# One block for expert layer and attention, first heads spread by ACT and DVE, fewer waits, float32r and turned logits

### What is the reference?

```python
x = x + 0.5 * ffn(layernorm(x))      # 1024 tokens of 256 features
x = x + attention(layernorm(x))      # 4 sequences of 256
x = x + 0.5 * ffn(layernorm(x))      # the same weights again

def ffn(x):            # 64 experts, best 6 per token, 32 places each, hidden 176
    scores = softmax(x @ gate_w.T)
    topk_w, topk_i = top_k(scores, 6)
    ...                # the first 32 tokens of each expert, in order of tokens
    y = (silu(buf @ w_gate) * (buf @ w_up)) @ w_down
    return combine(y, topk_w) + (silu(x @ sw_gate) * (x @ sw_up)) @ sw_down

def attention(x):      # 32 heads of 8 features, causal
    q, k, v = x @ Wq.T, x @ Wk.T, x @ Wv.T
    q, k = rope(q), rope(k)
    scores = q @ k.T * scale + bias[diag]      # bias in a band of 128
    m = maximum(max(scores), off)
    p = exp(scores - m)
    out = p @ v / (sum(p) + exp(off - m))
    return out @ Wo.T
```

### Which lines change?

- The first expert layer and attention share one block, so the barrier between them goes. The clearing of the semaphores moves into the second octet of heads.
- The projection and all rotations move into attention's program. DVE rotates tiles 0 to 6 ahead of the first pair and tile 7 between pairs 1 and 3. The deviations are computed earlier.
- The first two quads are spread by ACT (high parts) and DVE (low parts), instead of by POOL, and PE turns the first quad between two tiles of the projection.
- ACT copies the values from PSUM straight to their final place, where it went through another buffer before.
- DVE writes the quotient straight to the attention output, where POOL copied it before. The exponential works in place, and waits that others imply are left out.
- The heads are turned as float32r.
- In both expert layers the logits are computed turned, with 512 columns, and then transposed back.

The diff, cut to its core:

```diff
+PADDED_PARTS = ((slice(0, 2), slice(2, 4)), (slice(0, 4, 2), slice(1, 4, 2)))
+
+
+def head_rows(m, o, j, tile, which):
+
+    rows = roped_qk(m)[:, j // 2 * 2 + tile, which, bass.ds(o * 64 + j % 2 * 32, 32)]
+    return rows.rearrange("p (g d) -> p g d", g=4).unsqueeze(2).to_broadcast([P, 4, 2, HD])
+
+
+def first_highs(act, m, j, high):
+
+    for tile in range(2):
+        for which, (highs, _) in enumerate(PADDED_PARTS):
+            act.copy(m.qk_pad[:, j, tile, which, :, highs, :], head_rows(m, 0, j, tile, which)).then_inc(high, 1)
+
+
+def first_lows(vec, m, j, high, staged):
+
+    vec.wait_ge(high, 4 * j + 4)
+    for tile in range(2):
+        for which, (highs, lows) in enumerate(PADDED_PARTS):
+            to = m.qk_pad[:, j, tile, which, :, :, :]
+            vec.tensor_tensor(to[:, :, lows, :], head_rows(m, 0, j, tile, which),
+                              to[:, :, highs, :].bitcast(F32), ALU.subtract).then_inc(staged, 1)
...
     def take(t):
         act.wait_ge(qkv_psum, t + 1)
         act.copy(raw_qk(m, t), m.bank[4 + t % 2][:, :]).then_inc(qkv_copied, 1)
-        act.copy(raw_v(m, t), m.bank[t % 2][:, 0:DM]).then_inc(qkv_copied, 1)
-
-    for t in range(NT):
+        act.copy(v[:, t, :, 0:HD], v_bank(m, t)[:, 0:DM].rearrange("p (h d) -> p h d", d=HD)).then_inc(qkv_copied, 1)
+
+    def deviation(t):
         act.wait_ge(s.var_ready, t + 1)
         act.activation(m.std[:, t:t + 1], m.var_eps[:, t:t + 1], ACT.Sqrt).then_inc(s.std_ready, 1)
-        if t >= 1:
-            turn(t - 1)
-    turn(NT - 1)
+
+    deviation(0)
+    for t in range(NT):
+        for ahead in ((1,), (2,), (3,), (4, 5), (6, 7), (), (), ())[t]:
+            deviation(ahead)
+        turn(t)
+        beside(t)
...
         pe.wait_ge(s.xnT_act, t + 1)
+        if t == NT - 1:
+            beside()
...
+        if t == 4:
+            pe.wait_ge(x_ready, 4)
         for c in range(KC):
-            ins = pe.matmul(m.bank[t % 2][:, 0:DM], m.xnT[:, c, rows], w_qkv[:, c, 2 * DM:3 * DM],
+            ins = pe.matmul(v_bank(m, t)[:, 0:DM], m.xnT[:, c, rows], w_qkv[:, c, 2 * DM:3 * DM],
...
-            if first:
-                pool.wait_ge(qk_ready, 2)
-                for j in range(2):
-                    spread_heads(pool, m, 0, j, high_ready, 4 * j + 4, staged)
...
-            act.wait_ge(logits_psum, 1)
-            act.copy(logits[:, :, 0:E], logits_bank[:, :].rearrange("p (t e) -> p t e", e=E)).then_inc(logits_sb, 1)
+            for half in range(2):
+                act.wait_ge(turned_logits_psum, half + 1)
+                act.copy(logitsT[:, half * 512:half * 512 + 512], bank[4 + half][0:E, :]).then_inc(turned_logits_sb, 1)
+            for half in range(2):
+                act.wait_ge(logits_psum, half + 1)
+                act.copy(logits[:, 4 * half:4 * half + 4, 0:E],
+                         logits_banks[half][:, 0:4 * E].rearrange("p (t e) -> p t e", e=E))\
+                   .then_inc(logits_sb, 1)
...
-            for t in range(NT):
+            for half in range(2):
+                if first:
+                    pe.wait_ge(s.xnT_act, 2 * half + 2)
                 for c in range(KC):
-                    ins = pe.matmul(logits_bank[:, t * E:t * E + E], m.xnT[:, c, t * P:t * P + P], m.gate[:, c, :],
+                    ins = pe.matmul(bank[4 + half][0:E, :], m.gate[:, c, :], m.xnT[:, c, half * 512:half * 512 + 512],
                                     start=(c == 0), stop=(c == KC - 1))
-            ins.then_inc(logits_psum, 1)
+                ins.then_inc(turned_logits_psum, 1)
+            for half in range(2):
+                pe.wait_ge(turned_logits_sb, half + 1)
+                for t in range(4 * half, 4 * half + 4):
+                    ins = pe.transpose(logits_banks[half][:, t % 4 * E:t % 4 * E + E], logitsT[:, t * P:t * P + P], m.ident[0:E, 0:E])
+                ins.then_inc(logits_psum, 1)
...
-        neg_scores = w_qkv.rearrange("p c n -> p (c n)").rearrange("p (k j) -> p k j", k=4)
         neg_max = sb("neg_max", [P, 8, 2])
-        probs = sb("probs", [P, 8, P + S])
+        at = NT * 2 * DM + 2 * S
+        work = m.scratch[:, at:at + 8 * (P + S)].rearrange("p (k j) -> p k j", k=8)
...
-            sp.wait_ge(qk_ready, NT - EARLY)
-            sp.wait_ge(v_ready, B)
+            sp.wait_ge(qk_ready, NT)
...
-
-            def store(o, j):
-                pool.wait_ge(quad_out, o * 8 + (j + 1))
-                pool.tensor_copy(attn[:, j // 2 * 2:j // 2 * 2 + 2, bass.ds(o * 64 + j % 2 * 32, 32)],
-                                 heads_out[:, j % 2, :, :]).then_inc(attn_stored, 1)
...
-                wait_count(act, s_psum, quad * 2 - 2)
...
-                wait_count(act, turned_psum, quad - 1)
...
-                wait_count(act, pv_psum, i * 2 + (p // 2 - 1))
...
-                wait_count(act, pT_psum, n * 2 - 6)
                 for k in (2 * p, 2 * p + 1):
                     act.wait_ge(scored, i * 16 + (2 * k + 2))
-                    act.activation(probs[:, k, 0:P], neg_scores[:, k % 4, 0:P], ACT.Exp,
+                    act.activation(work[:, k, 0:P], work[:, k, 0:P], ACT.Exp,
                                    bias=neg_max[:, k, 0:1], scale=-1.0).then_inc(exp_done, 1)
...
+            def beside(t):
+                if t in (5, 6):
+                    act.wait_ge(qk_ready, 2)
+                    first_highs(act, m, t - 5, first_high)
+                if t == 4:
+                    act.activation(off_exp[:, 0, 0, 0:1], m.zeros[:, 0:1], ACT.Exp)
+
+            project_tiles_scalar(act, m, v, norm, qkv_psum, qkv_copied, beside)
             take_qkT(0, 0)
...
-                wait_count(vec, pv_psum, i * 2 + (p // 2 - 1))
...
-                vec.wait_ge(off_ready, quad + 1)
...
-                vec.wait_ge(attn_stored, max(1, quad))
-                vec.tensor_tensor(heads_out[:, q2, :, :].rearrange("p t (g d) -> p t g d", d=HD),
+                o, j = quad // 8, quad % 8
+                columns = slice(o * 64 + j % 2 * 32, o * 64 + j % 2 * 32 + 32)
+                vec.tensor_tensor(attn[:, j // 2 * 2:j // 2 * 2 + 2, columns].rearrange("p t (g d) -> p t g d", d=HD),
                                   sums[:, :, :, 0:HD],
...
-                vec.wait_ge(bias_loaded[o % 2], 16 * (P // COPIES) * (o // 2 + 1))
+                if i % B == 0 and p == 0:
+                    vec.wait_ge(bias_loaded[o % 2], 16 * (P // COPIES) * (o // 2 + 1))
                 vec.wait_ge(s_psum, n + 1)
-                wait_count(vec, exp_done, n * 4 - 4)
-
...
+                if n - 2 >= 0:
+                    take_probsT(i, p - 2)
                 if p % 2 == 1:
                     q2 = p // 2
+                    if i * 2 + (q2 - 2) >= 0:
+                        finish_quad(i * 2 + (q2 - 2), q2)
                     vec.wait_ge(scored, n * 4 + 4)
-                    wait_count(vec, off_ready, i * 2 + (q2 - 1))
...
+            vec.wait_ge(attention_loaded, 16 * 5)
+            rotate(0)
+            norm_tile_scale(vec, m, norm, NT - 1)
+            vec.tensor_scalar(neg_offset[:, :], m.offset[:, :], -1.0, None, ALU.mult).then_inc(neg_off_ready, 1)
+            for t in range(1, NT - 2):
+                rotate(t)
+                add(t - 1)
+            first_lows(vec, m, 0, first_high, first_staged)
+            add(NT - 3)
+            rotate(NT - 2)
+            first_lows(vec, m, 1, first_high, first_staged)
+            add(NT - 2)
             vec.wait_ge(neg_off_ready, 1)
-            by_pairs(pair)
+            pair(0, 0, 0)
+            pair(0, 1, 0)
+            rotate(NT - 1)
+            pair(0, 2, 0)
+            add(NT - 1)
+            pair(0, 3, 0)
+            for i in range(1, NQUAD // 2):
+                for p in range(4):
+                    pair(i, p, i // B)
...
-                        ins = pe.transpose(qk_bank[:, at:at + P],
-                                           qk_pad[:, q2, tile, which, :, :, :].rearrange("p g x d -> p (g x d)"),
-                                           m.ident[:, :])
+                        ins = pe.transpose(qk_bank[:, at:at + P].bitcast(F32R),
+                                           m.qk_pad[:, q2, tile, which, :, :, :].rearrange("p g x d -> p (g x d)"),
+                                           m.ident_r[:, :])
...
-                wait_count(pe, outT_ready, quad)
...
+            def beside():
+                pe.wait_ge(first_staged, 4)
+                turn_heads(0, 0)
+
+            project_tiles_tensor(pe, m, norm, attention_loaded, sums_added, qkv_psum, qkv_copied, beside)
+            pe.wait_ge(first_staged, 8)
             turn_heads(1, 1)
+            pe.wait_ge(qkv_copied, 2 * NT)
...
-            pe.wait_ge(attn_stored, NQUAD + 1)
+            pe.wait_ge(quad_out, NQUAD)
...
+        self.ident_r = sb("ident_r", [P, P], F32R)
+        self.qk_pad = sb("qk_pad", [P, 2, 2, 2, 4, 4, HD], F32R)
...
```

(88 more changed lines are left out.)

58 lines of the change are left out of this document (26 added, 32 removed).

### What did one profiled run look like?

How to read it: one execution, slowest core, us unless ns; L and a number is a source line. 1 busy time by engine, 2 the same in 40 slices (tenths; PEclk the granted TensorE clock), 3 DMA queues, 4 the chain that set the end, 5 groups by cost and what they waited for, 6 DMA issues and landing times. The chain is left out here.

```text
span 496.3 us, 10426 instructions
## 1 busy us (share of the span) xinstructions
PE 438.8 (88%) x3456; PEld 279.4 (56%) x3456; DVE 298.2 (60%) x1135; ACT 222.9 (45%) x590; POOL 150.3 (30%) x402
## 2 busy tenths in 40 slices
PE   3999899999979739999989899986789979999996
PEld 1735366565656427666665666655564526565655
DVE  6283324444463856899999999994818323344443
ACT  6220111111135458899999999984532010111110
POOL 2002524343000652545445455420000332444400
PEclk9999999999988955999999999998969999999999
DMA  8999589999790029705006000000060716999962
GB/s 264 374 365 366 165 301 384 339 344 332 212 134 0 0 74 366 263 13 76 1 3 86 3 3 1 3 1 1 1 230 30 228 52 250 351 338 349 352 199 87
DMA packets 27641, 86.06 MB, mean 173 GB/s; under 512 B 6723, under 2 KB 16580, under 8 KB 23492
## 3 DMA queue, kind: packets, MB, share of 16 engines
q1 hardware_dynamic: 20288, 78.03, 48.7%
q0 software_dynamic: 2560, 4.21, 2.9%
q10 hardware_dynamic: 4740, 3.15, 2.1%
HBM read 80.92 MB, written 4.46 MB: 172 GB/s over the span
## 5 line engine op out<-in xcount | busy, mean ns | idle before, releaser
L436 POOL DMA_INDIRECT ff_xg<-rows,ff_gather_index x32 | 32.5, 1016 | 160.3 <-DVE ff_gather_index L585 83.4
L1076 PE MATMUL bank<-ident,at_probs 128*128 128x128 f32 x384 | 69.0, 293 | 13.3 <-ACT at_probsT L933 8.2
L759 PE MATMUL bank<-ff_y,ff_select 128*128 128x256 f32 x512 | 75.1, 291 | 0.0
L508 ACT ACTIVATE ff_y<-bank,ff_slot_weight 128x256 fp32r<-128x256 f32 x32 | 15.2, 474 | 114.2 <-PE bank L748 114.2
L759 PEld LDWEIGHTS bank<-ff_y,ff_select 128*128 128x128 f32 x512 | 64.6, 190 | 2.3 <-issue 1.1
L944 ACT ACTIVATE at_probs<-scratch,at_neg_max 128x256 f32<-128x256 f32 x128 | 63.1, 493 | 0.0
L1076 PEld LDWEIGHTS bank<-ident,at_probs 128*128 128x128 f32 x384 | 41.9, 146 | 35.8 <-ACT at_probs L944 14.4
L1006 DVE CUSTOM_DVE_ANT_0 scratch<-bank,spare,at_neg_offset 128x256 f32<-128x256 f32 x128 | 61.4, 480 | 0.1
L942 ACT ACTIVATE at_probs<-scratch,at_neg_max 128x128 f32<-128x128 f32 x128 | 50.2, 393 | 11.7 <-PE bank L1076 7.5
L615 DVE TENSOR_TENSOR ff_h<-bank,ff_gsilu 128x176 f32<-128x176 f32 x32 | 10.9, 342 | 69.3 <-ACT ff_gsilu L500 69.3
L1004 DVE CUSTOM_DVE_ANT_0 scratch<-bank,spare,at_neg_offset 128x128 f32<-128x128 f32 x128 | 44.7, 349 | 11.2 <-issue 9.3
(11 more groups left out here) (132 smaller groups left out, 711.2 us busy)
## 6 DMA issues: line engine op xcount, KB each, us to landing
w_gu<-in_w_gu SPq DMA_DIRECT2D x24, 1408.0 KB, 13.7
w_lo<-in_w_lo SPq DMA_DIRECT2D x24, 512.0 KB, 14.3
spare<-in_w_gu SPq DMA_DIRECT2D x4, 1408.0 KB, 11.7
scratch<-in_w_gu SPq DMA_DIRECT2D x4, 1408.0 KB, 11.1
w_hi<-in_w_hi SPq DMA_DIRECT2D x24, 192.0 KB, 15.9
spare<-bias_rows_dram SPq DMA_DIRECT2D x32, 128.0 KB, 5.1
rows<-xn ACTq DMA_DIRECT2D x2, 1024.0 KB, 18.5
spare<-in_w_lo SPq DMA_DIRECT2D x4, 512.0 KB, 12.9
```

The costliest lines, as they stand in the source:

```text
L436: pool.indirect_dma_start(out=xg[:, n % AHEAD, :], out_offset=None, in_=w.rows, in_offset=bass.IndirectOffsetOnAxis(ap=gather_index[:, n:n ...
L759: ins = pe.matmul(sums(t), select[:, n % 2, t * P:t * P + P], y[:, n % 2, part, :], start=False, stop=(n == NC - 1), skip_group_check=True)
L1076: ins = pe.transpose(probs_banks[a][:, j * P:j * P + P], probs[:, (2 * p + a) % 8, j * P:j * P + P], m.ident[:, :])
```

### How fast was the old version?

| | |
|---|---|
| time, median of 3 runs | 495.95 us (495.44 to 497.11) |
| profiled execution, its own time | 498.06 us |
| its span in the profile | 496.3 us |
| PE busy | 438.8 us (88%) |
| DVE busy | 298.2 us (60%) |
| ACT busy | 222.9 us (45%) |
| POOL busy | 150.3 us (30%) |

### What was predicted before the run?

The prediction took ACT and DVE, busy 84.69 and 83.89 of 90 us, to limit the steady rounds. Its terms, 6 (seam) + 3 (clock) + 3.4 (rounds and store) + 2 (logits) = 14.4 us, gave 481.5 us, range 475 to 488.

### Did it help?

Run time went down by 3.2%.

The changed kernel takes 480.16 us (median of 4 runs, 479.22 to 480.47) against 495.92 us for the kernel before on the same chip (495.44 to 497.11). The ratio is 0.9676, with a 95% interval of 0.9654 to 0.9697: 15.8 us, or 3.2%, faster. The profiled spans are 477.4 and 496.3 us.

A forecast was written before the change was run, and what follows sets the result against it.

The forecast's parts named there:

- The seam: Between first expert layer and attention: scoring starts near 175, 7 us earlier; displaced rotation costs 2, table load leaves; net 6 us.
- ACT and DVE spread the first heads while PE still projects: End of the projection: heads spread before it ends, at about 171; 1 to 2 us added for spreading, no separate gain.
- The table load: Start of attention: the load of 1.28 us leaves the start, counted within the net 6 us.
- The rounds: Attention's steady rounds: fewer waits and cheaper head turns win at most some 6% of 155 us; 3 us taken.
- the store that leaves the tail: End of attention: the store no longer in the tail, 0.4 us.
- The clock: Early attention, 186 to 200 us: without PE's long idle most of the stretch stays fast; 3 of 5 us won.
- The turned logits: Both expert layers: second half of the chain overlaps and the clock should rise earlier; 1 us won in each.
- The way to a slower time: Attention: clock low for 35 us loses 12 more, turned logits cost 2 each; about 499 us; chance of slower 0.03.

### Why was the prediction right in its total and wrong in its terms?

The forecast was 481.5 us and the time is 480.16, inside the range of 475 to 488. The total came out by errors that offset each other. The main cause of the 15.8 us is the place where expert layer and attention meet, followed by the thinned waits; the turned logits are third. In the traces, from the first sum of the first expert layer (DVE adds the layer's output to x) to the first scoring it takes 33.24 us instead of 41.50 (8.3 us less), attention itself takes 153.97 us instead of 160.05 (6.1 us less), and the second expert layer 3.8 us less. The traces differ by 18.9 us and the medians by 15.8, so such stage figures add up to more than the change is worth.

**The seam.** The prediction had scoring start 7 us earlier, at 175; it starts at 175.16 instead of 182.35. Of the reasons that it gave, the first was that ACT and DVE spread the first heads while PE still projects. That step failed: with POOL spreading them in the changed kernel, all turned after the projection, the kernel took 479.07 us and scoring came no later (32.39 us after the first sum against 33.24). The prediction left out the order of the standard deviations: computed early, they let DVE rotate each tile as it is projected, with gaps between the tiles. With the deviations late and POOL spreading, the kernel took 483.11 us and scoring came 4.7 us later, because POOL's copies were held up until DVE's rotations ended and PE waited for them (3.76 and 1.20 us). So early deviations made POOL fast enough. Whether ACT and DVE as spreaders would have done the same with late deviations was not run.

What that late kernel still gains over the one before is 4.4 us: it has no barrier, the values need no second copy (2.19 us of ACT between the copies of the first two quads, before), and DVE no longer rotates two tiles (3.75 us) in front of the first scoring. The prediction had named the last two, but not the barrier. The three were not separated; in the trace of before, 2.98 us lie between POOL's last spread (end at 175.52) and PE's first turn in the new block (178.50). The table load, which the prediction also counted here, ran at 182.80, behind the first scoring, and so has no part in the 8.3 us.

**The rounds.** The prediction took 3 us for fewer waits and cheaper head turns. The period per quad (four heads of one sequence) went from 4.744 us to 4.581, and with all thinned waits back it was 4.738 again and the kernel took 486.82 us. So the waits alone are worth 0.157 us per quad, about 5 us over 31 periods: the term was mis-sized, too small. The float32r turns are worth nothing that shows: with float32 turns the kernel took 479.94 us at a period of 4.577. The vanished store, the in-place exponential and DVE's other order leave together no more than the 0.006 us between 4.738 and 4.744. In this loop waits that others imply cost time although nothing waited for was late: DVE's five are two thirds of the effect (period 4.684 with them alone back, 482.77 us), and ACT's four and PE's one, which were not separated, the rest. For the store that leaves the tail the prediction took 0.4 us; in the traces PE waited 1.05 us behind attention for POOL's last copy before, and 0.76 us for DVE's quotient after, 0.3 us less.

**The clock.** The prediction counted 3 of 5 us. The low clock (0.50) lasted from about 175 to 199 us before and about 177 to 187 after. The stretch from first scoring to DVE's subtraction for the fourth quad shrank from 20.42 to 19.87 us, although it now holds tile 7's rotation of some 2 us and no longer the table load of 1.28; so what the clock gave back there is about 1.3 us (0.55 + 2 - 1.28), and somewhat more if a part of the table load was hidden. This is an estimate from these rows, and no run separated it; it is less than the 3. Where PE turned the outputs behind attention, the clock was 1.00 after and 0.62 before, and the 16 turns took 1.97 instead of 3.48 us, most of the 1.80 us of that stage. That isn't shown to be the change's doing: the kernel with POOL spreading has the same instructions there, a clock of 0.64 and 5.73 us instead of 4.20. No term of the prediction had it.

**The turned logits.** The prediction gave them 1 us in each expert layer, with the clock rising earlier as a reason. The reason held in the second layer and the size failed in both. The second layer gained 3.8 us (144.07 us to the end instead of 147.90, and 147.83 with the logits as before). The clock rose while the turned logits ran (granted clock 0.51, then 0.99) and not behind them, so that the four records of the shared matmuls that follow took 1.98 us instead of 3.73, and the search for each expert's tokens came 2.2 us earlier; a second fall of the clock, to 0.75, which both kernels with upright logits had and none with turned ones, makes up the rest. The first layer gained nothing in this trace: its index was ready at 36.7 instead of 40.1 us, but the gather waited until 39.7 us for the rows to land in DRAM, and PE, which had run dry, did its first chunk at the low pace (2.60 us instead of 1.42). That too varies: in the one kernel with turned logits whose clock held there (POOL spreading), the first layer's first sum came at 138.25 us, 2.6 us sooner than before. With the logits as before in both layers the kernel took 483.28 us, 3.1 us more.

**The way to a slower time.** It was a low clock deep into attention, for 35 us. The low stretch was 10 us.

**What stays open.** The first sum of the first expert layer lies between 138.25 and 143.84 us in kernels with the same code up to there. That spread of 5.6 us is as large as several of the effects, and is why the stages above were compared from event to event. 5.0 us of it are already there when the first chunk's output is weighted (58.38 to 63.41 us), and the clock between 50 and 60 us goes with it: 1.00 in the earliest, 0.72 in the latest. The kernel with the shortest wait of PE for the first gathered rows (1.02 us) kept its clock. What makes that wait longer or shorter was not tried.

### What carries over to other kernels?

When three engines are each 90% busy or more in one loop, count waits as work and drop those that another wait implies. Look at more than the busiest engine: ACT was the busiest here (78.00 of 80 us), yet DVE's waits (75.16 of 80 us) were two thirds of the cost. Don't let POOL copy in the shadow of a DVE that works back to back on two SBUF tensors; finish DVE's work early or leave gaps. Before speeding up the producer of one input, look at when the other input lands, and remember that PE's low clock after a wait can cost more than the lead was worth.

### What did the runs show of the hardware?

- A POOL cast of 128x64 elements, 0.236 us in the median, took 6.26 us in the kernel before and 7.44 us with the deviations late, each time while DVE ran its rotations (tensor-tensor operations on two SBUF tensors) back to back. In the attention rounds, where DVE's scoring reads one operand from PSUM, four casts kept to 0.77 us. The Trainium skill, page "SBUF — State Buffer", section "SBUF: two separate sides", says that a DVE operation with two SBUF inputs and a POOL operation that reads SBUF contend for one pair of ports, as an exclusive lock held for the whole instruction. The trace agrees in that POOL's cast is held up, and shows besides that POOL can lose through a whole series of DVE instructions: the four casts were done only about when the series ended (172.3 and 174.1 us) or, with early deviations, in the gaps in which DVE waited for the next tile, where four casts took 2.34 us.
- A store of 1 MB, issued at 14.07 us, landed only after 25.6 us, among weight loads; the DMA share over the first 40 us was 0.97. In the second expert layer the same store landed after 12.9 us.
